# New step order, LayerNorm outputs written once, a third expert sum and the weight split on GpSimd, unread matmuls, in an eight-core vision tower

## The diff under test

The order of steps is written anew on all engines, SyncE's and GpSimd's loops are unrolled into the tables, and six edits go with it: LayerNorm outputs have C columns, and `lo_part` reads rows 0 to 63 and writes 64 to 127; `sum_experts` also adds the last part for pairs 0 to 2; `split_w1` moves to GpSimd, in four steps; the load of the experts' block is issued late; `setup_wqk` is cut out of `setup_biases`; and `unread` matmuls are added, eight in the setup, 24 in the tail.

```diff
-LN = {"a": 1, "m": 2, "3": 1, "4": 1, "5": 1, "6": 1}
+LN = {"a": 1, "m": 1, "3": 1, "4": 1, "5": 1, "6": 1}
+SUMS = (3, 3, 3, 2)
...
-        MLP_BANKS = (None, None, (2, 3), (1, 7))
+        MLP_BANKS = (None, None, (2, 3), (1, 3))
...
-        n3 = per_pair("n3", [CH, G, 2 * C + 1])
+        n3 = per_pair("n3", [CH, G, C + 1])
...
-                for k in range(2):
-                    tt(y_n[j][:, :, k, :], centred[:, :, :], scale, ALU.mult).then_inc(S["ln_m"], 1)
+                tt(y_n[j][:, :, :], centred[:, :, :], scale, ALU.mult).then_inc(S["ln_m"], 1)
...
+            def split_w1(b):
+                if b == 0:
+                    pool.wait_ge(S["w_experts"], 16)
+                w = slice(4 * b, 4 * b + 4)
+                nc.gpsimd.tensor_scalar(w1_hi[:, w, :], K["w1"][:, w, :], 1.0, None, ALU.mult).then_inc(S["w1_split"], 1)
+                pool.wait_ge(S["w1_split"], 2 * b + 1)
+                nc.gpsimd.tensor_tensor(w1_lo[:, w, :], K["w1"][:, w, :], w1_hi[:, w, :].bitcast(F32),
+                                        ALU.subtract).then_inc(S["w1_split"], 1)
...
+                    (first_x, 0, 0), (load, "tok"), (first_x, 0, 1), (load, "attn"), (load, "late"), (first_x, 1, 0),
...
+                    (read_v, 2, 0), (write_ctx, 1, 2), (load, "experts"), (write_v, 3), (write_ctx, 1, 3),
...
-            pe.wait_ge(S["warm"], 1)
-            for _ in range(4):
-                mm(bank[2][:, 0:PAIR], hid[:, 0, 0, 0:128], hid[:, 0, 0, :])
+            def unread(late):
+                if late:
+                    pe.wait_ge(S["relu_done"], HCH * NP)
+                    mm(bank[7][:, 0:192], ident[:, :], w_tok[:, 0:3, :].rearrange("p q c -> p (q c)"))
+                else:
+                    pe.wait_ge(S["warm"], 1)
+                    mm(bank[2][:, 0:PAIR], hid[:, 0, 0, 0:128], hid[:, 0, 0, :])
...
-                pe.wait_ge(S["prod_sum"], 2 * j + 2)
+                pe.wait_ge(S["prod_sum"], sum(SUMS[:j + 1]))
                 pe.wait_ge(S["prod_done"], EP * (j + 1))
+                left = (0, *range(SUMS[j] + 1, EP))
                 for g in range(G):
-                    for ep in (0, EP - 1):
+                    for ep in left:
...
+                if MLP_BANKS[j] and k == 1:
+                    if (j, ready) == (3, "l2_ff"):
+                        pe.wait_ge(S["l2_gelu"], 6)
+                    if (j, ready) == (2, "l3_ff"):
+                        pe.wait_ge(S["l2_gelu"], 8)
+                    if (j, ready) == (3, "l3_ff"):
+                        pe.wait_ge(S["l3_gelu"], 6)
...
-                nc.scalar.activation(x_in[j][:, :], src[:, 0:PAIR], ACT.Copy).then_inc(S[hi], 1)
+                nc.scalar.activation(x_in[j][0:C, :], src[0:C, 0:PAIR], ACT.Copy).then_inc(S[hi], 1)
...
-                tt(x_in[j][C:128, :], src[C:128, 0:PAIR], x_in[j][C:128, :].bitcast(F32),
+                tt(x_in[j][C:128, :], src[0:C, 0:PAIR], x_in[j][0:C, :].bitcast(F32),
```

More of the change, by code:

```diff
@@ L976, in _ @@
-                    (l3_w, 2), (l3_in, 2, 0), (l3_in, 2, 1), (l2_out, 3), (l3_wi, 2), (l3_out, 2), (turn_l3, 3),
-                    (l3_w, 3), (l3_in, 3, 0), (l3_in, 3, 1), (l3_wi, 3), (l3_out, 3),
+                    (unread, 0), (unread, 0), (unread, 0), (unread, 0), (unread, 0), (unread, 0), (tok_part, 0, 0, 2),
+                    (tok_part, 0, 2, 4), (tok_part, 0, 4, 6), (h0_turn, 0), (setup_a,), (unread, 0), (setup_biases,),
+                    (unread, 0), (turn_a, 0), (setup_wqk,), (g_mm, 0, 0), (v_mm, 0), (setup_kqv,), (g_mm, 0, 1),
@@ new lines, in _ @@
+                    (turn_xm, 3), (ff1, 2, 0), (l1_g, 0), (ff1, 2, 1), (moe_out, 1), (ff1, 2, 2), (gate_mm, 3),
+                    (ff1, 2, 3), (l1_qm, 0), (ff1, 2, 4), (ff2, 2, 0), (ff2, 2, 1), (turn_l1, 1), (l1_mt, 0), (ff1, 2, 5),
+                    (turn_gate, 3), (ff1, 2, 6), (l1_attn, 0), (ff1, 2, 7), (l1_k, 1), (ff1, 3, 0), (ff2, 2, 2),
+                    (ff2, 2, 3), (l1_kt, 1), (turn_l2, 0), (ff1, 3, 1), (l1_g, 1), (moe_out, 2), (l2_in, 0, 0),
+                    (ff1, 3, 2), (l1_qm, 1), (l2_in, 0, 1), (ff1, 3, 3), (l1_mt, 1), (l2_out, 0), (l1_attn, 1),
@@ L978, in _ @@
+                    (l3_out, 1), (unread, 1), (turn_l3, 3), (l3_out, 2), (l3_w, 3), (l3_in, 3, 0), (l3_in, 3, 1),
+                    (l3_wi, 3), (l3_out, 3),
             ):
```

445 lines of the change are left out of this document (208 added, 237 removed).

## What the kernel has to compute

```
h = patches @ W.T + b
h = h + attention(layernorm(h))              # 8 query heads, one key and one value head, softmax over 196 tokens
h = h + moe(layernorm(h))                    # 8 experts 64 -> 256 -> 64, relu, softmax over the best 2 of 8
h = h + linear_attention_block(layernorm(h)) # own LayerNorm, 8 heads, softmax of q over 4 ranks, of k over tokens,
                                             # then LayerNorm, gelu MLP 64 -> 256 -> 64
h = h + routed_ffn(layernorm(h))             # the 97 tokens of highest weight of 196: tanh-gelu MLP 64 -> 256 -> 64, times weight
```

## Where the time went without the edit

| | |
|---|---|
| time, median of three runs | 290.29 us (290.05 to 291.85) |
| span of the profiled execution, slowest core (2) | 288.8 us |
| spans of the eight cores | 278.8 to 288.8 us |
| busy: TensorE, VectorE, ScalarE, GpSimd | 254.2, 184.4, 151.2, 61.1 us |
| DMA moved | 19.64 MB, mean 68 GB/s |

### One profiled run, no edit

How to read it: one execution, slowest core, us unless ns; L and a number is a source line. 1 busy time by engine, 2 the same in 40 slices (tenths; PEclk the granted TensorE clock), 3 DMA queues, 4 the chain that set the end, 5 groups by cost and what they waited for, 6 DMA issues and landing times.

```text
span 288.8 us, 5114 instructions; the slowest of 8 cores (278.8 to 288.8 us)
## 1 busy us (share of the span) xinstructions
PE 254.2 (88%) x1744; PEld 178.8 (62%) x1744; DVE 184.4 (64%) x627; ACT 151.2 (52%) x458; POOL 61.1 (21%) x93
## 2 busy tenths in 40 slices
PE   6769799999999999999899996999996896997954
PEld 3564565656566566655575763866873784986843
DVE  0140586879859668677846267498779749575352
ACT  2001766667877757766175552856585315602730
POOL 5010010010001000030414126134264315043141
PEclk9755999999999999999999997999999555555775
DMA  7993301172303231134344140401300000000000
GB/s 164 303 324 106 132 2 43 34 205 83 100 1 94 63 78 56 23 104 108 85 106 93 22 91 1 112 4 40 76 2 1 0 2 0 0 0 15 16 15 14
DMA packets 12538, 19.64 MB, mean 68 GB/s; under 512 B 2456, under 2 KB 9792, under 8 KB 11872
## 3 DMA queue, kind: packets, MB, share of 16 engines
q1 hardware_dynamic: 12512, 19.31, 25.0%
HBM read 15.25 MB, written 4.06 MB: 67 GB/s over the span
## 4 chain that ended last, share of the span: by engine, by line
PE 61%; DVE 14%; DMA 11%; ACT 7%; issue 5%; SPq 1%; POOLq 0%; POOL 0%; DVEq 0%; ACTq 0%
PE bank L535 48%; PE bank L674 6%; DMA x_px<-comb_scratch 5%; DMA pack_late<-in_late_dram 5%; ACT prob L999 4%; PE bank L622 3%; DVE nmax L1291 2%; PE bank L698 2%; DVE pack_experts L1275 1%; DVE ctx_sb L1173 1%; DMA comb_scratch<-comb_t 1%; DVE prob_t L1302 1%; DVE x_in L1173 1%; DVE y_a L1275 1%; PE bank L875 1%
## 5 line engine op out<-in xcount | busy, mean ns | idle before, releaser
L999 ACT ACTIVATE prob<-bank,nmax 98x196 f32<-98x196 f32 x128 | 52.8, 434 | 20.4 <-DVE nmax L1291 20.1
L1053 ACT ACTIVATE hid<-bank,pack_late 128x392 f32<-128x392 f32 x64 | 34.0, 582 | 22.5 <-PE bank L535 22.3
L1291 DVE TENSOR_REDUCE nmax<-bank 98x2 f32<-98x392 f32 x64 | 32.9, 556 | 11.3 <-PE bank L535 11.1
L674 PEld LDWEIGHTS bank<-pack_tok,prob 98*98 98x98 f32 x256 | 22.4, 127 | 13.3 <-issue 9.4
L535 PE MATMUL bank<-x_a,g_sb 64*98 64x196 f32 x256 | 27.4, 341 | 3.6 <-ACT prob L999 3.6
L674 PE MATMUL bank<-pack_tok,prob 98*98 98x98 f32 x256 | 29.2, 252 | 0.7 <-ACT prob L999 0.4
L999 ACT ACTIVATION_READ_ACCUMULATOR prob<-bank,nmax 98x1 f32 x128 | 27.6, 216 | 0.0
L535 PEld LDWEIGHTS bank<-x_a,g_sb 64*98 64x98 f32 x256 | 19.4, 161 | 10.5 <-issue 9.0
L535 PE MATMUL bank<-hid,pack_experts 128*64 128x392 f32 x128 | 25.5, 523 | 0.1
L535 PE MATMUL bank<-x_in,w_hi 128*128 128x392 f32 x64 | 24.6, 385 | 0.9 <-DVE ctx_sb L1173 0.8
L535 PE MATMUL bank<-prob_t,v_tok 98*64 98x392 f32 x128 | 24.5, 503 | 1.0 <-DVE prob_t L1302 0.6
(11 more groups left out here) (183 smaller groups left out, 476.9 us busy)
## 6 DMA issues: line engine op xcount, KB each, us to landing
x_px<-in_x_dram SPq DMA_DIRECT2D x3, 1176.0 KB, 9.3
ctx_scratch<-ctx_sb SPq DMA_DIRECT2D x16, 196.0 KB
ctx_r<-ctx_scratch SPq DMA_DIRECT2D x8, 392.0 KB, 4.1
x_px<-comb_scratch SPq DMA_DIRECT2D x4, 392.0 KB, 6.9
g_sb<-comb_scratch SPq DMA_DIRECT2D x4, 392.0 KB, 5.2
...
```

The costliest lines, as they stand in the source:

```text
L674: last = nc.tensor.transpose(bank[PT_BANK[t % 2]][0:CH, q * CH:(q + 1) * CH], p[:, 4 * hh + q, tc * CH:(tc + 1) * CH], ident[0:CH, 0:CH])
L999: last = nc.scalar.activation(prob[c][0:CH, n * TOK:(n + 1) * TOK], bank[b][0:CH, i * TOK:(i + 1) * TOK], ACT.Exp, bias=nmax[c][:, n:n + 1 ...
L1053: nc.scalar.activation(hid[:, ep % 2, q % 4, :], ff1_bank(j, q)[:, 0:PAIR], ACT.Relu, bias=b1_c[:, q:q + 1]).then_inc(S["relu_done"], 1)
L1291: V.tensor_reduce(nmax[c][:, n:n + 3:2], bank[slot_banks("q", j, s // 2)[k % 2]][0:CH, 0:PAIR].rearrange("p (n t) -> p n t", n=2), AX_X, A ...
```

## Forecast, written ahead of the run

The prediction took TensorE as the bound nearly everywhere, at its lower clock in setup and tail. From core 2's span, 288.8 - 2.5 - 1 - 6 - 10 = 269.3, plus 1.5 to the timed median: 270.8 us, range 260 to 284.

## On the chip

The edit saved 9.4% of the run time.

The changed kernel takes 261.78 us (median of five, 259.77 to 262.32), where the kernel before, beside it, took 290.29 (286.5 to 295.76). The ratio is 0.9057, 95% interval 0.8965 to 0.9149. Those 9 us are the lesson: the attention and the order of the tail gave more than was booked, and the clock that the value counted on did not come back on the slowest core. Medians here are of all executions, and ratios compare, on one chip, those in which neither group of four cores was slowed by a lower clock than the other (two of the four of fill_both).

What follows compares the result with a forecast made beforehand.

Steps and rivals of the forecast that it cites:

- Setup, -2.5: Setup up to the first scores: half of the stretch stays at the low clock, -2.5 us (0 to -7).
- Attention, -1 (+3 to -4): Attention: the new order wins part of TensorE's 7.5 us idle; VectorE's lost split counts nothing; -1 us.
- The contention of GpSimd's ports, +3 at worst: Attention: GpSimd's weight splits could slow VectorE through shared ports; priced at 0, +3 us at the worst.
- Experts, -6: Experts: shorter moe_out and the hole in 173 to 180.5 us gone, -6 us together (-2 to -7).
- The third sum: Experts: the third sum on GpSimd halves moe_out's records for pairs 0 to 2, -0.67 us each, -2.0 us.
- the hole of core 2: Experts, 173 to 180.5 us: turn_gate(1) earlier starts the round trip about 4 us sooner; hole goes, -4 us.
- comb_t of pair 1 ahead of the first weigh: Experts: sign of being right, comb_t of pair 1 stored before the first weigh.
- Tail, -10 (-14 clock, +4 fillers): Tail: clock staying up gives -14 us, 24 unread matmuls cost 4; sum -10 us (-3 to -17).
- the prediction's own sign of being wrong: Tail: the clock at 0.5 behind the last relu would show the forecast wrong.
- the fillers' +4: Tail: 24 unread matmuls of 0.3 us at full clock, 7 us, partly in holes; charged 4 us.
- The term for LayerNorm: Tail: outputs written once save VectorE about 0.09 us each; -1.5 to -2 us, set against bank 3's waits.
- Rival (d): Tail becomes a latency chain, TensorE well below full, setup warm: -17 and -6, 259 to 262 us; chance 0.12.

Runs made afterwards that it cites:

- fill_both: Changed kernel plus five unread matmuls in the hole behind the last expert product and three wide ones ahead of setup_biases; 254.94 us, ratio to before 0.8639.
- before_gate: Kernel before, with only turn_gate(1), h1_turn(3) and add_attention(3) moved ahead of ff2(0,2) and weigh(0,0); 287.29 us, ratio 0.9855.
- ln_twice: Changed kernel with VectorE's LayerNorm outputs written twice side by side again; 263.57 us.
- fill_more: Kernel with setup and tail holes filled, plus two more wide unread matmuls ahead of setup_biases and four more in the tail; 253.15 us, ratio to before 0.8684.
- no_late_unread: Changed kernel without the 24 unread matmuls of its tail; 263.51 us, ratio to before 0.9025.

## Looking back

### Why the prediction came out as it did

**Setup, -2.5: mis-sized, -1.3.** The reason was right in kind. The hole ahead of pack_late (2.04 us) was closed by one matmul only, and not half but nearly all of the 12.3 us ran at 0.5. The outer end of the range, -7, is near what a closed hole gives: in fill_both the first scores come 6.1 us ahead of before on average (23.6 for 29.7), 4.7 of them more than in the changed kernel.

**Attention, -1 (+3 to -4): -6.9, outside its own range, and the step that failed.** It took the idle 7.5 us of TensorE as something that a new order can win or lose "a part of", and counted VectorE's loss of the split as nothing since VectorE was not the bound. The new order left 2.0 us of it, and the split is worth 1.5 us even in the old order, 4 in the new. Here VectorE, busy 79% of the time and in order, stood ahead of the bound at its hand-overs. There was a second miss, which does not bear on core 2: I read cores 2 and 5, and cores 4 and 7 of before lost 6.2 us more in the attention (core 4):

```profile
34.00:40.00 6.00, 6.00 (x36) 4.64 (x37) 4.30 (x18) 3.17 (x14) 1.01 (x1) 0.50 0.00 0
40.00:50.00 10.00, 10.00 (x48) 5.49 (x46) 5.04 (x13) 3.99 (x19) 0.00 (x0) 0.50 0.02 3
```

The clock was at 0.50 from 34 to 50 us, behind 6 us in which TensorE was busy 4.16; after, no core does this. The contention of GpSimd's ports, +3 at worst, does not show: the splits ran 1.5 and 1.27 us a piece from 95.57 us on, with VectorE's nmax at 0.52 to 0.57 us beside them.

**Experts, -6: -8.0 against core 2, -4.7 against core 5.** The third sum is exact, and the wait behind the hole of core 2 went as argued, though less early: comb_t of pair 1 came 3.2 us sooner in the changed kernel, counted from the first expert product (1.3 in before_gate), for the 4 of the prediction. The other 2 us or so that every core got were not in the sum; 0.4 of them is the single LayerNorm copy (ln_twice), and no run here takes the rest apart. Of the prediction's sign, comb_t of pair 1 ahead of the first weigh did not come: it was stored at 149.48, the first weigh began at 147.33. It was enough, since weigh(1,0) waited for no DMA.

**Tail, -10 (-14 clock, +4 fillers): -13.6, and a term was missing.** The -14 stood on a clock that stays up, and on five cores, the slowest among them, it was at 0.5 behind the last relu, the prediction's own sign of being wrong. On core 0 it was 0.51 for 13 us, and the tail still lost 13.6. What the sum lacked is the order, booked at nothing: without any late unread matmul, at 0.50 for 17 to 31 us, the new order's tail is 55.5 us for 61.8 on six cores of before, 6.3 us (some of it the single LayerNorm copy). Whether the clock's term was too large depends on the core it is held against. For those six, clock and fillers together are 2 us in the old order, and order, clock and fillers 12.4 on a core that stays up. For core 2, whose 68.3 us the prediction started from, the old order with fillers gives 8.5 us on the typical core (59.8) and 10.7 on the one that kept its clock longest (57.6), close to the -10. So the -10 was near the mark for what it named, and the number came out by something it did not name.

Of the fillers' +4 nothing shows at full clock: nine more of them (fill_more) left the tail at 49.5; for the first 24 themselves no run gives the price. At half clock they seem to cost: with 17.1 us of it the tail took 56.3 us with them (after, core 7) and 53.4 without (no_late_unread, core 4), though the clock fell at different places.

The term for LayerNorm, set against the waits of bank 3, has the size it was given, 1.9 us, but not by 0.09 us a piece. The 399 ns of the earlier trace rows are a mean in which two pieces took 1.04 and 0.63 us beside GpSimd additions; the other 14 took 0.33 to 0.35 us, and most of the narrow ones 0.30 to 0.32. So a piece saves 0.03 us, and the rest is `n` (830 to 564 ns), the meetings with GpSimd and the drops.

Rival (d), a tail that becomes a latency chain, is what happened on the cores that kept the clock; in core 5's chain of the tail the largest entries are now VectorE's `prob_t` (13.6%) and `pack_experts` (11.0%), where TensorE's matmuls had 39.4% before. Its other half, a warm setup, did not come, so that its number, 259 to 262, was met on half of its reasons. That the time lies inside the prediction's own range, 1.8 us from its end, is in part luck: three of the four terms were too small and one too large.

**The other signs.** Last relu at 202.5 us (forecast near 210). No hole behind ff2(1,0). Cores within 5.0 us (forecast closer than 10). The first scores came at 27.6 to 28.9 us, on six cores behind the 26 to 28. TensorE's busy share, unread records included, is 0.90 and 0.91 in the two stretches at full clock above, not below 0.85; over the whole tail of core 5 it is 0.77.
